# Experts' outputs summed in PSUM, the gate's weights put on their hidden rows, leaky on ScalarE

### Which function is being tuned?

```python
logits = (x @ wt.T + g @ wg.T) / 2
scores = softmax(logits)                  # 8 experts
topk_w, topk_idx = top_k(scores, 2)
topk_w = topk_w / (topk_w.sum(-1) + 1e-20)
gp = leaky(einsum('th,ehm->etm', x, w_gate))   # slope 0.01, m = 128
up = einsum('th,ehm->etm', x, w_up)
y_all = einsum('etm,emh->eth', gp * up, w_down)
y = (y_all[topk_idx] * topk_w).sum(1)
p = leaky(x @ sw_gate) * (x @ sw_up) @ sw_down # 256 wide: two experts more
y = y + p
```

### What does the change do?

The two experts that are always on come first. The down products of all ten experts add up in two banks (6 and 7), and VectorE adds these to x once at the end. The gate's weights go on the hidden rows: they are turned, spread over the partitions by a matmul with a picking matrix, copied to SBUF by ScalarE, and VectorE multiplies the up product by them. ScalarE takes leaky (Prelu) in place of a copy. The gate's logits are computed in split float16 within expert 0's matmuls, and the two largest are found by comparing all pairs, in place of max and index instructions. Banks 4 and 5 serve gate, weights and network in turn. Expert 1's low half moves from GpSimd to VectorE, experts 0 to 2 are loaded first, and small tensors come packed in fewer loads, the gate's on ScalarE's queue.

```diff
-        MLP_TURN = ((0, 3), (5, 7))
-        MLP_HIDDEN, MLP_HEADS = (1, 4), (6, NE)
-        MLP_STATS, MLP_NORM = (2, 5), (3, 6)
+
+
+        SHARED = NE - E
+        MLP_TURN = ((1, 3), (5, 7))
+        MLP_HIDDEN, MLP_HEADS = (2, 4), (6, 8)
...
         def weights_halved(e):
-            return (first_w_low, 1) if e == 0 else (w_low, e)
...
+            return (first_w_low, e + 1) if e < 2 else (w_low, e - 1)
+
+        def y_bank(t):
+
+            return bank[6 + t // 2][:, (t % 2) * D:(t % 2 + 1) * D]
...
         def _(sp):
             sp.dma_start(x[:], a["x"].rearrange("(t p) d -> p t d", p=P)).then_inc(x_loaded, 16)
             load_expert(sp, 0)
+            load_expert(sp, 1)
+            load_expert(sp, 2)
             mlp_rows(sp, 0)
-            load_expert(sp, 1)
             mlp_rows(sp, 1)
-            sp.dma_start(wtT, a["wt"]).then_inc(gate_loaded, 16)
-            sp.dma_start(wgT, a["wg"]).then_inc(gate_loaded, 16)
-            sp.dma_start(condT, a["cond_own"]).then_inc(gate_loaded, 16)
-            load_expert(sp, 2)
...
+            def gate_logits():
+
+                pe.wait_ge(gate_low, 1)
+                pe.wait_ge(gate_max, 1)
+                for t in range(T):
+                    o, tile = bank[SIDE[1]][:, t * E:(t + 1) * E], slice(t * P, (t + 1) * P)
+                    for k in range(KC):
+                        for xn_, wn in ((0, 0), (0, 1), (1, 0)):
+                            pe.matmul(o, x16[:, xn_, k, tile], wt16[:, wn, k, :], start=(k == 0 and xn_ == 0 and wn == 0), stop=False)
+                    ins = pe.matmul(o, condb, wgT, start=False, stop=True)
+                ins.then_inc(gate_done, 1)
+
+            def turn_token_weights():
+
+                pe.wait_ge(cw_ready, 1)
+                for t in range(T):
+                    ins = pe.transpose(bank[SIDE[1]][:].bitcast(F16)[0:2 * E, t * P:(t + 1) * P],
+                                       cw16[:, t, :, :].rearrange("p c e -> p (c e)"), ident16[:])
+                ins.then_inc(cwT_done, 1)
+
+            def spread_token_weights(pair):
+
+                if pair == 0:
+                    pe.wait_ge(picks_ready, 1)
+                    pe.wait_ge(cwT_copied, 1)
                 else:
-                    ins = pe.matmul(o, condb, wgT, start=False, stop=True)
-                    if t == T - 1:
-                        ins.then_inc(gate_done, 1)
+                    pe.wait_ge(cwb_copied, 2 * pair)
+                if pair == 2:
+                    pe.wait_ge(mlp_hT, 1)
+                if pair == 3:
+                    pe.wait_ge(mlp_read, T)
+                for j in range(2):
+                    pe.matmul(bank[SIDE[j]][:], pick[:, 2 * pair + j, :], cwT16, start=True, stop=True).then_inc(cwb_done, 1)
...
-                    o = bank[4 + 2 * (e % 2) + t // 2][:, (t % 2) * D:(t % 2 + 1) * D]
+
+                    o = y_bank(t)
                     hh, hl = (h16[:, e % 2, half, t * P:(t + 1) * P] for half in range(2))
-                    pe.matmul(o, hh, wdh, start=True, stop=False)
-                    pe.matmul(o, hh, wdl, start=False, stop=False)
-                    pe.matmul(o, hl, wdh, start=False, stop=True).then_inc(y_done, 1)
+                    pe.matmul(o, hh, wdh, start=(e == 0 and t % 2 == 0), stop=False, skip_group_check=True)
+                    pe.matmul(o, hh, wdl, start=False, stop=False, skip_group_check=True)
+                    pe.matmul(o, hl, wdh, start=False, stop=(e == NE - 1), skip_group_check=True).then_inc(y_done, 1)
...
                         pe.wait_ge(first_w_low, 1)
                     if part == 2:
                         pe.wait_ge(x_low, KC)
+                        gate_logits()
                     for w in range(2):
...
             first_gate_up()
             gate_up(1)
+            turn_token_weights()
             for e in range(NE):
                 if e + 2 < NE:
                     gate_up(e + 2)
-
-                if e == 0:
-
-                    pe.wait_ge(gate_max, 2)
-                elif e in MLP_TURN[0] + MLP_TURN[1] + MLP_HIDDEN + MLP_HEADS:
-                    pe.wait_ge(y_added, T * e)
+                if e < E // 2:
+                    spread_token_weights(e)
+                down(e)
+                side_banks_read(e)
                 for stage in range(2):
                     if e in MLP_TURN[stage]:
-                        network_turn(MLP_TURN[stage].index(e), stage, free_banks(e))
+                        network_turn(MLP_TURN[stage].index(e), stage, SIDE)
                 if e in MLP_HIDDEN:
-                    network_hidden(MLP_HIDDEN.index(e), free_banks(e))
+                    network_hidden(MLP_HIDDEN.index(e), SIDE)
                 if e in MLP_HEADS:
...
-                if e:
+                if e >= 2:
                     act.wait_ge(w_scaled, e + 1)
...
-            def g_copy(e):
+            def g_act(e):
                 act.wait_ge(gu_done, e + 1)
-                nc.scalar.activation(gcopy[e % 2], bank[e % 2][:], ACT.Copy, scale=1 / WEIGHT_SCALE).then_inc(g_copied, 1)
+                nc.scalar.activation(gleaky[e] if e < SHARED else bank[e % 2][:], bank[e % 2][:], ACT.Prelu,
+                                     scale=1 / WEIGHT_SCALE, alpha=LEAKY).then_inc(g_leaky, 1)
+
+            def token_weights(pair):
+
+                for j in range(2):
+                    act.wait_ge(cwb_done, 2 * pair + j + 1)
+                    nc.scalar.activation(cwb[2 * pair + j], bank[SIDE[j]][:], ACT.Copy,
+                                         scale=1 / (CW_SCALE * WEIGHT_SCALE)).then_inc(cwb_copied, 1)
...
+            dve.wait_ge(gate_high, 1)
+            vec.scalar_tensor_tensor(wt16[:, 1], wtT, WEIGHT_SCALE, wt16[:, 0], ALU.mult, ALU.subtract).then_inc(gate_low, 1)
+            vec.tensor_scalar(condb, condT.to_broadcast([G, P]), WEIGHT_SCALE, None, ALU.mult).then_inc(gate_max, 1)
+            dve.wait_ge(w_scaled, 2)
+            vec.scalar_tensor_tensor(w16[1][:, 1], wload[1], WEIGHT_SCALE, w16[1][:, 0], ALU.mult, ALU.subtract
+                                     ).then_inc(first_w_low, 1)
...
             def hidden(e):
-                dve.wait_ge(g_copied, e + 1)
-                vec.scalar_tensor_tensor(gleaky[e % 2], gcopy[e % 2], LEAKY, gcopy[e % 2], ALU.mult, ALU.max
-                                         ).then_inc(g_leaky, 1)
+                if e >= SHARED:
+                    dve.wait_ge(cwb_copied, e - SHARED + 1)
+                    dve.wait_ge(gu_done, e + 1)
+                    vec.tensor_tensor(weighted[e % 2], bank[2 + e % 2][:], cwb[e - SHARED], ALU.mult).then_inc(u_weighted, 1)
                 dve.wait_ge(g_leaky, e + 1)
                 await_(dve, h_low, e - 1)
-                vec.scalar_tensor_tensor(hT[e % 2], bank[2 + e % 2][:], 1 / WEIGHT_SCALE, gleaky[e % 2], ALU.mult, ALU.mult
+                if e >= SHARED:
+                    dve.wait_ge(u_weighted, e - SHARED + 1)
+                    vec.tensor_tensor(hT[e % 2], bank[e % 2][:], weighted[e % 2], ALU.mult).then_inc(h_ready, 1)
+                    return
+                vec.scalar_tensor_tensor(hT[e % 2], bank[2 + e % 2][:], 1 / WEIGHT_SCALE, gleaky[e], ALU.mult, ALU.mult
                                          ).then_inc(h_ready, 1)
...
-            step(vec.memset(cw[:, E:NE, :], 1 / WEIGHT_SCALE))
+            hidden(0)
             dve.wait_ge(gate_exp, 1)
             link(vec.tensor_reduce(r1[:, 1, :], sc, AX_X, ALU.add))
             link(vec.reciprocal(r1[:, 2, :], r1[:, 1, :]))
             link(vec.tensor_tensor(sc, sc, r1[:, 2, :].unsqueeze(2).to_broadcast([P, T, E]), ALU.mult))
...
+            theirs = sc.unsqueeze(2).to_broadcast([P, T, E, E])
+            its = sc.unsqueeze(3).to_broadcast([P, T, E, E])
+            step(vec.tensor_tensor(same, theirs, its, ALU.is_equal))
+            step(vec.tensor_tensor(above, theirs, its, ALU.is_gt))
+            dve.wait_ge(earlier_ready, 1)
...
+            link(vec.tensor_tensor(same, same, earlier.unsqueeze(1).to_broadcast([P, T, E, E]), ALU.mult))
+            link(vec.tensor_tensor(above, above, same, ALU.add))
+            link(vec.tensor_reduce(rank, above, AX_X, ALU.add))
+            link(vec.scalar_tensor_tensor(chosen, rank, 1.5, sc, ALU.is_lt, ALU.mult))
+            link(vec.tensor_reduce(r1[:, 3, :], chosen, AX_X, ALU.add))
+            link(vec.tensor_scalar(r1[:, 4, :], r1[:, 3, :], 1e-20, None, ALU.add))
+            link(vec.reciprocal(r1[:, 5, :], r1[:, 4, :]))
+            link(vec.scalar_tensor_tensor(cw, chosen, CW_SCALE, r1[:, 5, :].unsqueeze(2).to_broadcast([P, T, E]),
+                                          ALU.mult, ALU.mult))
+            link(vec.tensor_copy(cw16[:, :, 0, :], cw))
+            vec.tensor_tensor(cw16[:, :, 1, :], cw, cw16[:, :, 0, :], ALU.subtract).then_inc(cw_ready, 1)
+            hidden(1)
+            dve.wait_ge(cwT_done, 1)
```

(190 more changed lines are left out.)

111 lines of the change are left out of this document (32 added, 79 removed).

### Where does the old version spend its time?

The page is one execution under the profiler, slowest core; times in us unless marked ns, Lnnn a source line. Parts: engine busy times, 40 slices in busy tenths (PEclk is TensorE's granted clock), DMA queues, the critical chain, the costliest instruction groups (busy, mean ns, idle before and its releaser), DMA issues.

```text
span 372.6 us, 9306 instructions; the slowest of 8 cores (362.1 to 372.6 us)
## 1 busy us (share of the span) xinstructions
PE 317.4 (85%) x3310; PEld 255.6 (69%) x3310; DVE 300.5 (81%) x933; ACT 242.1 (65%) x636; POOL 146.9 (39%) x208
## 2 busy tenths in 40 slices
PE   2479979697879999978978799999888977999893
PEld 1156646343858999968867489999767864888682
DVE  0286999978689999997385889999984677999964
ACT  3246554334379999997214699999985034799950
POOL 3182449146653222100165645555200347465201
PEclk9857999899999999999999699999999987899999
DMA  4749991000704544473000032532621000000000
GB/s 127 220 109 299 329 328 58 0 5 3 258 14 157 172 162 157 127 234 106 4 0 0 6 81 75 168 105 73 182 76 58 0 2 1 17 16 7 19 2 28
DMA packets 18846, 35.24 MB, mean 95 GB/s; under 512 B 3920, under 2 KB 10576, under 8 KB 17776
## 3 DMA queue, kind: packets, MB, share of 16 engines
q1 hardware_dynamic: 18224, 29.39, 26.6%
q10 hardware_dynamic: 576, 5.24, 3.9%
HBM read 31.99 MB, written 0.34 MB: 87 GB/s over the span
## 4 chain that ended last, share of the span: by engine, by line
PE 31%; DVE 28%; ACT 16%; issue 10%; POOL 6%; DMA 6%; SPq 1%; DVEq 0%; POOLq 0%; ACTq 0%
ACT over L1273 7%; PE bank L812 6%; PE bank L978 5%; ACT over L1283 4%; DVE over L1766 4%; DMA over<-in_experts_dram 3%; DVE over L1776 3%; PE bank L966 3%; PE bank L967 3%; DMA qB<-qT 3%; PE bank L839 2%; PE bank L733 2%; DVE x L1511 2%; DVE over L1403 2%; POOL rstd L543 1%
## 5 line engine op out<-in xcount | busy, mean ns | idle before, releaser
L1273 ACT ACTIVATE over<-over,nmax 128x512 f32<-128x512 f32 (+3 forms) x160 | 91.3, 574 | 4.1 <-DVE nmax L1766 4.1
L1766 DVE CUSTOM_DVE_ANT_0 over<-bank,bias_space,sn 128x512 f32<-128x512 f32 (+3 forms) x160 | 86.4, 555 | 5.6 <-PE bank L967 4.5
L1776 DVE SCALAR_TENSOR_TENSOR over<-bank,over 128x512 f16<-128x512 f32 (+1 forms) x128 | 73.6, 582 | 11.0 <-ACT over L1283 10.6
L1283 ACT ACTIVATE over<-bank 128x512 f16<-128x512 f32 (+1 forms) x128 | 65.6, 519 | 13.4 <-PE bank L978 12.5
L978 PE MATMUL bank<-ident,over 128*128 128x128 f32 x416 | 66.8, 279 | 7.0 <-DVE over L1776 5.6
L978 PEld LDWEIGHTS bank<-ident,over 128*128 128x128 f32 x416 | 48.0, 143 | 16.8 <-ACT over L1273 8.5
L966 PE MATMUL bank<-kh,qT 128*128 128x512 f16 (+3 forms) x160 | 49.3, 318 | 4.2 <-DMA qB<-qT 2.0
L967 PE MATMUL bank<-kl,qB 65*128 65x512 f16 (+3 forms) x160 | 49.6, 318 | 0.0
L647 POOL TENSOR_TENSOR qs<-qn,qs 128x512 f16<-128x512 f32 (+1 forms) x21 | 20.9, 996 | 56.8 <-DVE qs L1708 56.8
L997 PE MATMUL bank<-vh,over 128*128 128x64 f16 x416 | 41.4, 193 | 0.5 <-DVE over L1776 0.5
L999 PE MATMUL bank<-vh,over 128*128 128x64 f16 x416 | 41.4, 193 | 0.0
(11 more groups left out here) (175 smaller groups left out, 734.8 us busy)
## 6 DMA issues: line engine op xcount, KB each, us to landing
bias_space<-bias_rows SPq DMA_DIRECT2D x16, 512.0 KB, 4.5
bias_space<-in_bias_dram SPq DMA_DIRECT2D x4, 1280.0 KB, 14.5
bias_space<-in_bias_dram ACTq DMA_DIRECT2D x4, 1280.0 KB, 6.6
over<-in_experts_dram SPq DMA_DIRECT2D x10, 384.0 KB, 7.1
over<-in_L_cond_Wq_dram SPq DMA_DIRECT2D x2, 1024.0 KB, 7.7
over<-in_L_cond_Wout_dram SPq DMA_DIRECT2D x2, 1024.0 KB, 8.3
qB<-qT SPq DMA_DIRECT2D x14, 128.0 KB, 2.8
wq<-in_L_cond_Wq_dram SPq DMA_DIRECT2D x1, 1024.0 KB, 9.5
```

Of the source, the lines that this page charges most:

```text
L1273: nc.scalar.activation(w, w, ACT.Exp, bias=nmax[it.n % 2][:, t, h:h + 1], scale=-1.0, accum_out=rsum[it.n % 2][:, t, h:h + 1]).then_inc(ex ...
L1283: nc.scalar.activation(prh[h][:, at:at + n], psT[number % 2][:, 0:n], ACT.Copy, scale=PROB_SCALE).then_inc(prT_high, 1)
L1766: vec.tensor_tensor_reduce(pr[h][:, offs[t]:offs[t] + n], psS[number % 3][:, 0:n], bt, negd, sn[it.n % 2][:, t, h:h + 1], ALU.add, ALU.min ...
L1776: vec.scalar_tensor_tensor(prl[h][:, at:at + n], psT[number % 2][:, 0:n], PROB_SCALE, prh[h][:, at:at + n], ALU.mult, ALU.subtract).then_i ...
```

### How long did it take before?

| | |
|---|---|
| time, median of 3 | 376.07 us (375.66 to 393.79) |
| profiled execution | 374.36 us; span of its slowest core 372.6 us |
| spans of the cores | 362.1 to 372.6 us |
| busy, share of the span | TensorE 85%, VectorE 81%, ScalarE 65%, GpSimd 39% |
| last addition of an expert to x, slowest core | starts at 92.28 us |

### Faster or slower?

New time over old: 1.0287, so slower.

| | before | changed |
|---|---|---|
| time, median | 376.72 us (4 runs) | 388.02 us (4 runs) |
| ratio | | 1.0287, 95% interval 1.0228 to 1.0346 |
| profiled execution | 374.36 us | 387.2 us |
| spans of the cores | 362.1 to 372.6 us | 377.3 to 385.5 us |
| last down product of the experts ends, median of the 8 cores | 84.8 us | 94.0 us |

The kernel is slower, by 2.9%. The experts' stage ends 9.2 us later (94.0 - 84.8); the medians of the spans rise by 9.9 us on one die and 12.6 us on the other (369.8 to 379.7, 366.4 to 379.0). Most of the loss is in the stage that the change touches.

What follows compares the result with a forecast made beforehand. VectorE was taken to bound the experts' stage after 40 us, TensorE once VectorE is relieved. From 376 us, 6 us at the head and 3.5 us from relief gave 366.5 us, between 359 and 374.

Steps and rivals of the forecast that it cites:

- VectorE set the pace: Experts' stage before the attention layers, after 40 us: VectorE was taken as the limit, busy 9.90 us of ten, TensorE 8.96 to 9.03.
- its relief worth 3.5 us: Between 30 and 90 us: less VectorE work gains at most 6 us, TensorE becoming the limit; counted as 3.5 us after waits.
- the 16 forecast: Net VectorE work removed, about 16 us: additions into x and leaky products go, products with the gate's weights and ranking come.
- The shared side banks ... add waits, so I count 3.5 us: Weights and bias network take the side banks in turn; the added waits cut a gain of at most 6 us to 3.5.
- Eight wide ones join: TensorE in the experts' stage: it keeps its own products and eight wide ones are added; no time was given for them.
- The head: Up to expert 2's products: earlier load and VectorE halving of expert 1 start expert 2 near 24 us instead of 30; 6 us.
- a little delayed by the wait for the gate's weights: Expert 2's start near 24 us was expected to slip only a little for this wait; the head still counted 6 us.
- the forecast 9.5 us: Whole gain forecast: 6 us at the head and 3.5 us from VectorE's relief.
- All of it reaches the end: The full gain in the experts' stage shortens the kernel, as layer 1 starts when the experts' sum is normalised.
- ScalarE would stay below TensorE: Experts' stage: ScalarE gets eight evictions more but loses scalings, so it stays less busy than TensorE.
- Leaky and silu in different tables, the way to slower: ScalarE: four silu calls cost eight table loads of 1.28 us; with side banks' waits about 381 us; slower given chance 0.05.

### Why was the prediction wrong?

Forecast were 366.5 us and a faster kernel; measured were 388.02 us, 2.9% slower than before (ratio 1.0287, 1.0228 to 1.0346).

**Main cause.** The change orders the work so that TensorE, whose list is worked through in order, waits four times for VectorE in the experts' stage: 6.1 us for the ranking of the gate's scores, 4.1 us for the bias network's normalisation, 3.1 us until VectorE has read the network's rows out of the side banks (4 and 5), and 1.7 us at the network's second turn, together 15.0 us on core 0. Behind the long ones its granted clock is at 1.2 in place of 2.4 GHz (0.52 of full speed over the 5.3 us behind the first). With two steps of the network earlier in VectorE's list and expert 2's gate and up products ahead of the turning of the weights, no work taken out, the kernel took 373.9 us in place of 387.2, ratio 0.9952 to the kernel before: all of the loss came back. The network's steps alone brought 387.2 to 375.9 us; expert 2's products alone brought the median span of the cores of one die from 379.0 to 375.3 us.

**VectorE set the pace: right; its relief worth 3.5 us: not in this order.** In the kernel before, with 36 of the 40 additions to x cut to 8 columns, the time fell by 4.6 us (ratio 0.9879) for 7.8 us less work on VectorE. The change took 17.1 us off it on core 0 (64.76 to 47.67), about the 16 forecast. But TensorE was idle 15.35 us of the stage instead of 11.29: waits of 6.6 us for VectorE and 4.6 us for GpSimd went, the 15.0 us came.

**"The shared side banks ... add waits, so I count 3.5 us": the step that failed.** It set at most 6 us of gain against 2.5 us of waits. The waits at the network's two steps alone were 7.2 us (4.1 + 3.1), and 11.3 us of the time went with them when those steps came earlier. The wait of 3.1 us could be read from the diff: the weights of experts 8 and 9 may be spread only when the network's rows have been read from the same banks, and this read stands in VectorE's list behind expert 5's hidden rows, which need the products that TensorE does just before. Less other work on VectorE does not shorten such a wait, since each engine waits for the other in it: on core 0 VectorE was idle for 1.00 us until those products ended, then TensorE for 3.09 us while VectorE did two hidden products and the read.

**"Eight wide ones join": a term left out of the sum.** The products that spread the weights, and the turning, took TensorE 2.8 and 0.6 us on core 0, about the 3.1 us by which its busy time in the stage grew. The forecast named them and put them at nothing. They are not the main cause, as the loss came back with them in place.

**The head, the stretch up to expert 2's products, would give 6 us, "a little delayed by the wait for the gate's weights": wrong in size.** Expert 2's products started at 27.1 us instead of 27.2 (medians of the cores), where 24 instead of 30 was forecast; the 30 was read on the slowest core. The loads and the split of expert 1 did come earlier, and TensorE ended expert 1 at about 21 us on core 0, but then waited 6.08 us for the ranking and ran expert 2's twelve products in 5.25 us instead of 2.75. With these products ahead of the wait, and the network's steps early, they started at 20.1 us and on core 0 the 24 products of experts 1 and 2 ran at full clock. Even then the forecast 9.5 us were not there: layer 1's first matmul started 2.8 us earlier than in the kernel before (84.6 instead of 87.5 us, medians of the cores), and TensorE was still idle 8.9 us of the stage on core 0.

A part of the ranking's length is contention with GpSimd. On core 0 VectorE's 128x256 comparison took 0.43 us, and the product of the same size behind it 1.68 us, while GpSimd split expert 3's weights:

```profile
20.33 0.43 DVE L1530 TENSOR_TENSOR over<-over 128x256 f32<-128x256 f32 x1
...
21.20 1.68 DVE L1534 TENSOR_TENSOR over<-over 128x256 f32<-128x256 f32 x1
22.91 1.26 DVE L1535 TENSOR_TENSOR over<-over 128x256 f32<-128x256 f32 x1
```

```profile
20.72 1.87 POOL L569 TENSOR_TENSOR over<-over 128x768 f16<-128x768 f32 x1 [3.58 <-ACT over L1178]
22.55 1.33 POOL L573 TENSOR_TENSOR over<-over 128x512 f16<-128x512 f32 x1
```

The long product ends at 22.88 us, 0.3 us after GpSimd's first instruction (20.72 + 1.87), the next one at 24.17 us, 0.3 us after its second. The Trainium skill says in "SBUF — State Buffer", section "Who interferes with whom", that a VectorE instruction with two inputs in SBUF contends with a GpSimd instruction that reads SBUF, and that the one that comes second blocks. The trace agrees: these products have two SBUF inputs each, start after GpSimd's and end just behind them. On another core the long times fall elsewhere: GpSimd's next instruction of this kind ran from 23.85 us on core 0, and the 128x32 step at L1537 took 1.05 us there; on core 3 it ran from 26.35 us, L1537 took 0.20 us and the later L1541 1.47 instead of 0.19 us. No run here took GpSimd's split away, so the price of it in the whole time stays open.

**All of it reaches the end: right for the loss.** The stage ended 9.2 us later and the medians of the spans rose by 9.9 and 12.6 us on the two dies. Some 2 us of that arise behind the stage: from layer 1's first matmul to the end it took 280.7 us before, 282.9 us in the changed kernel and 282.8 us with both reorderings (medians of the cores). No run here shows why.

**ScalarE would stay below TensorE: right.** It was busy 37.19 of the 83.90 us of the stage on core 0.

**Leaky and silu in different tables, the way to slower: not what happened.** Until the attention there are three table loads of 1.28 us, as many as before: one stands ahead of the first silu, and on core 0 ScalarE goes from leaky to silu and back three more times without one. Of this way to slower the side banks' waits came true, the table loads did not.

### What carries over to other kernels?

- Where an engine that is relieved hands its results to one that works through a list in order, ask for every wait of that list what stands ahead of the awaited step in the other list. With 17.1 us less work on VectorE the kernel was 2.9% slower; with two of its steps and one of TensorE's earlier it was 0.5% faster.
- Two uses that share a bank in turn make one wait for the read of the other. If that read comes behind work that needs the waiting engine's last product, the wait stays however little else the reading engine has to do.
- Price a wait of TensorE with the slow matmuls behind it. With the network's two steps earlier, 5.7 us less idle time came with 4.7 us less busy time for the same 356 matmuls.

### What was not expected of the hardware?

TensorE's granted clock fell behind waits of 3 to 6 us in the middle of the stage, not only at its start. On core 0 the twelve 128x512 products of an expert took 5.25 us behind the 6.08 us wait, 3.34 us behind the 4.08 us wait and 2.75 us at full clock. The granted clock over the stage was 0.89 before, 0.90 in the changed kernel, 0.95 with the network's two steps early and 0.98 with both reorderings. The Trainium skill says in "TensorE: Matmul & The Clock Gate", section "What's actually happening", that the engine runs at 1.2 GHz when it has been idle. The trace agrees, with the 5.25 us and a granted clock of 0.52 over them.

An addition into x cut from 256 to 8 columns still took 218 ns, against 476 ns: narrowing it to a thirty-second took off little more than half of its time.
